# One-hots of the edge types for sixteen tiles at once, and the node features' product in eight parts, in a four-layer graph network on one core

**Profiler page.** The page is one execution under the profiler, slowest core; times in us unless marked ns, Lnnn a source line. Parts: engine busy times, 40 slices in busy tenths (PEclk is TensorE's granted clock), DMA queues, the critical chain, the costliest instruction groups (busy, mean ns, idle before and its releaser), DMA issues.

```text
span 1017.9 us, 13755 instructions
## 1 busy us (share of the span) xinstructions
PE 929.6 (91%) x5116; PEld 723.7 (71%) x5116; DVE 670.6 (66%) x1444; ACT 447.2 (44%) x793; POOL 197.4 (19%) x150
## 2 busy tenths in 40 slices
PE   4788799799996899999998599999999999999995
PEld 3555687688884677777766458888888888888862
DVE  8769875577776788888999555554555445444434
ACT  6424222444445577676766223334333333333321
POOL 1000000343435166557662000000000000000000
PEclk9977798899997999999999899999999999999998
DMA  7103112300002233333322200000000000030000
GB/s 261 42 10 130 55 55 86 146 1 1 1 1 77 74 115 116 106 113 106 124 87 89 73 16 16 11 11 22 11 11 10 11 11 11 12 135 1 1 0 21
DMA packets 26600, 55.42 MB, mean 54 GB/s; under 512 B 4422, under 2 KB 4954, under 8 KB 25374
## 3 DMA queue, kind: packets, MB, share of 16 engines
q1 hardware_dynamic: 26534, 54.55, 16.0%
HBM read 37.21 MB, written 17.33 MB: 54 GB/s over the span
## 4 chain that ended last, share of the span: by engine, by line
PE 45%; DVE 7%; ACT 1%; issue 0%; DVEq 0%
PE PS L1094 11%; PE PS L1111 6%; PE PS L1110 6%; PE PS L1109 6%; PE PS L771 4%; PE PS L772 4%; DVE MSG L1552 2%; PE PS L765 2%; PE PS L1097 1%; PE PS L1096 1%; DVE U L1544 1%; PE PS L1174 1%; PE PS L1163 1%; PE PS L1131 1%; DVE U L1539 1%; DVE U L1548 1%
## 5 line engine op out<-in xcount | busy, mean ns | idle before, releaser
L771 PE MATMUL PS<-MSG,EN 128*128 128x512 f32 x512 | 205.4, 401 | 15.1 <-DVE MSG L1552 14.3
L772 PE MATMUL PS<-MSG,EN 128*128 128x512 f32 x512 | 200.6, 392 | 0.0
L771 PEld LDWEIGHTS PS<-MSG,EN 128*128 128x128 f32 x512 | 96.6, 189 | 50.3 <-DVE MSG L1552 29.0
L772 PEld LDWEIGHTS PS<-MSG,EN 128*128 128x128 f32 x512 | 96.7, 189 | 19.4 <-issue 0.2
L726 ACT ACTIVATE MSG<-U 128x512 fp32r<-128x512 f32 x64 | 40.4, 632 | 156.1 <-DVE U L1655 156.1
L1650 DVE TENSOR_TENSOR HT<-U,HT 128x512 fp32r<-128x512 f32 x64 | 44.3, 692 | 97.8 <-ACT U L729 97.8
L1109 PE MATMUL PS<-W2S,HT 128*128 128x512 f32 x256 | 99.6, 389 | 0.0
L1110 PE MATMUL PS<-W2S,HT 128*128 128x512 f32 x256 | 99.6, 389 | 0.0
L1111 PE MATMUL PS<-W2S,HT 128*128 128x512 f32 x256 | 99.6, 389 | 0.0
L1650 DVE TENSOR_TENSOR MSG<-U,MSG 128x512 fp32r<-128x512 f32 x64 | 44.3, 692 | 82.5 <-ACT U L729 82.5
L462 POOL TENSOR_SCALAR ST<-src_row,node_col 128x512 fp32r<-128x512 uint8 x32 | 49.8, 1569 | 238.4 <-PE PS L914 173.8
(11 more groups left out here) (294 smaller groups left out, 1866.6 us busy)
## 6 DMA issues: line engine op xcount, KB each, us to landing
WN<-l_filter_w SPq DMA_DIRECT2D x64, 256.0 KB, 2.6
l_filter_w<-WN SPq DMA_DIRECT2D x32, 256.0 KB, 2.0
l_filter_w<-W2S SPq DMA_DIRECT2D x32, 256.0 KB, 2.0
L<-in_ea64T SPq DMA_DIRECT2D x32, 128.0 KB, 2.7
WN<-in_L_WT SPq DMA_DIRECT2D x2, 1024.0 KB, 6.0
LW<-in_L_W1ab SPq DMA_DIRECT2D x1, 2048.0 KB, 7.6
WN<-in_L_W SPq DMA_DIRECT2D x2, 1024.0 KB, 5.3
LW<-in_L_W SPq DMA_DIRECT2D x1, 2048.0 KB, 10.8
```

The source lines that it names most:

```text
L771: pe.matmul(o, lhsT, hi, start=start, stop=False, skip_group_check=skip)
L772: return pe.matmul(o, lhsT, lo, start=False, stop=stop, skip_group_check=skip)
```

**Timings so far.**

| what | value |
|---|---|
| time, median of 3 runs | 1020.89 us (1020.18 to 1024.14) |
| profiled execution: time, span | 1019.66 us, 1017.9 us |
| busy TensorE, VectorE, ScalarE, GpSimd | 929.6, 670.6, 447.2, 197.4 us |
| one one-hot of the types, VectorE, 8x1024 (line 1339, eight of them) | 0.735 us |
| one sum of a chunk's type terms, VectorE (line 1369, eight of them) | 0.336 us |
| digit search, exponentials and first message | 100.6 to about 187 us of the span |

**Reference program.**

```python
h = (x @ W.T).reshape(n, h_, d_)
e_src = einsum("ehd,hd->eh", h[src], a_src)
e_dst = einsum("ehd,hd->eh", h[dst], a_dst)
e = leaky_relu(e_src + e_dst, 0.2)
e = e * (1.0 + et_emb[edge_type])
e = e * edge_weight[:, None]
e_max = zeros((n, h_)).at[dst].max(e)
e = exp(e - e_max[dst])
e_sum = zeros((n, h_)).at[dst].add(e)
alpha = e / (e_sum[dst] + 1e-10)
out = zeros((n, h_, d_)).at[dst].add(h[src] * alpha[:, :, None])
```

**Patch.** The types are no longer sent as bytes through the scratch rows and turned into one-hots chunk by chunk. They are loaded at the start as a table of 128 partitions, in which partition 8a+b holds the types of tile a of each group of sixteen; one comparison with b makes the one-hots of all 64 tiles, and four matmuls with a block-diagonal table of the embeddings (`type_emb`) give the type terms of all edges. From them VectorE makes one factor for each edge and head, (1 + embedding) times edge weight. The product of the node features is cut into its eight matmuls, one behind each chunk, with its weights in another buffer that is loaded earlier, and ScalarE moves the product out after filter tile 11. The attention terms are made for the first half of the turned features as soon as that half is there. The scores of the first seven chunks get their slope and factor before the last chunk is read.

```diff
@@ -176,7 +175,9 @@
         EN16 = HT_16[:].rearrange("p (t n) -> p t n", t=T)
         DT16 = [MSG_16, flat(LW).bitcast(BF16)]
         ST16 = ST_16[:].rearrange("p (s h e) -> p s h e", s=2, h=NH)
-        T8 = EB_16[:].rearrange("p (s e) -> p s e", s=2)
+        type_1h = EB_16[:].bitcast(F32)[:, 0:E // NQ]
+        type_emb = EB_16[:].bitcast(F32)[:, E // NQ:E // NQ + NQ * HD].rearrange("p (a b) -> p a b", a=NQ)
+        type_factor = EB_16[:].bitcast(F32)[:, 0:T * HD].rearrange("p (t h) -> p t h", t=T)
         SN16 = [t[:, 0:T // 2 * N].rearrange("p (t n) -> p t n", t=T // 2) for t in (TAB_16, W2S_16)]
 
         P24 = TAB_16[:, 4 * NH * C:4 * NH * C + 3 * T * HD].rearrange(
@@ -187,13 +188,12 @@
         A_sd = u(3420, KC * 2 * HD)
         Wa = u(3484, KC, 2 * HD)
         src_neg = u(0, T)
-        idx_runs = u(128, 3, T).bitcast(I32)
+        idx_runs = u(128, 2, T).bitcast(I32)
         dis = u(400, NH)
         hW = u(1024, NH, C)
         hT = u(2048, KC, N)
         l1_t = u(2056, NH, C)
-        typ = u(0, E // 4)[0:HD].bitcast(U8)
-        l1_em = u(3072, T, HD)
+        typ = u(512, E // NQ).bitcast(I32)
         v_bits = u(512, T * HD)
         active = u(1024, T, HD)
         d_bits = u(1536, T * HD)
...
@@ -327,6 +328,8 @@
                 load(sp, a_col[:], d["a_cols"], "l1_vectors")
             if layers > 1:
                 load(sp, emb[:], d["emb"], "l1_vectors")
+            if layers > 1:
+                load(sp, typ, d["types"], "types")
             if layers > 2:
                 load(sp, Win[:], d["Win"], "l2_weights")
             if layers > 2:
@@ -361,13 +364,11 @@
                 load(sp, LW[:, 0:KC], d["L1_W"], "L1_Wn")
                 load(sp, V[:, 1], row(d["L1_gamma"]), "l1_affine")
                 load(sp, V[:, 2], row(d["L1_beta"]), "l1_affine")
-                sp.wait_ge(sem("l0_hW_ps"), 2)
-                load(sp, WN[:], d["L1_WT"], "L1_W")
+                sp.wait_ge(sem("l0_count"), 1)
+                load(sp, L1W, d["L1_WT"], "L1_W")
                 sp.wait_ge(sem("f_split"), 2)
                 rbf(0)
                 rbf(1)
-                sp.wait_ge(sem("x_done"), 1)
-                load(sp, typ, rows8[2].partition_broadcast(HD), "types")
                 rbf(2)
                 rbf(3)
                 for c in range(NCH):
@@ -446,6 +447,7 @@
                       allow_small_or_imprecise_dtypes=True).then_inc(sem("iotas"), 1)
             pool.iota(node_col[:], [[P, NH]], base=0, channel_multiplier=1,
                       allow_small_or_imprecise_dtypes=True).then_inc(sem("iotas"), 1)
+            pool.iota(part[:, 2:3].bitcast(I32), [[0, 1]], base=0, channel_multiplier=1).then_inc(sem("iotas"), 1)
             pool.iota(upper[:], [[1, NQ], [0, HD]], base=0, channel_multiplier=0,
                       allow_small_or_imprecise_dtypes=True).then_inc(sem("iotas"), 1)
 
...
@@ -591,15 +591,16 @@
                 transposed("n1", 3, hT)
                 act.wait_ge(sem("in_l2_weights"), 80)
                 filter_soft(0)
-                act.wait_ge(sem("l1_h_ps"), 1)
-                for h in range(NH):
-                    act.activation(TAB[:, 0, 0, h], bank(5 + h), ACT.Copy).then_inc(sem("l1_tab_hi"), 1)
 
                 if layers > 2:
                     act.wait_ge(sem("in_ew"), 16)
                     filter_soft(1)
                     for t in range(KP * G):
                         filter_evict(t)
+                        if t == FILTER_A[NCH] - 1:
+                            act.wait_ge(sem("l1_h_ps"), 1)
+                            for h in range(NH):
+                                act.activation(TAB[:, 0, 0, h], bank(5 + h), ACT.Copy).then_inc(sem("l1_tab_hi"), 1)
                         if t % G == G - 1 and t // G + 2 < KP:
                             filter_soft(t // G + 2)
                     act.preload_act_table_set("natural_log_exp_and_others")
...
@@ -807,6 +808,12 @@
             m.then_inc(sem("l0_deg"), 1)
             hW_part(6)
             hW_part(7)
+            if layers > 1:
+                pe.wait_ge(sem("l1_types"), 1)
+                for g in range(T // NQ):
+                    m = pe.matmul(bank(7)[:, g * NQ * HD:(g + 1) * NQ * HD], type_1h[:, g * P:(g + 1) * P],
+                                  type_emb.rearrange("p a b -> p (a b)"), start=True, stop=True)
+                m.then_inc(sem("l1_em_ps"), 1)
             for part in range(2):
                 pe.wait_ge(sem("l0_hW"), part + 1)
                 for h in range(NH):
...
@@ -858,12 +865,13 @@
             if layers > 1:
 
                 transpose_nodes("n1", Hn, 3)
-                pe.wait_ge(sem("turned"), 2 * TURNS.index("n1") + 2)
                 pe.wait_ge(sem("l1_wa"), 1)
-                for h in range(NH):
-                    for k in range(KC):
-                        m = pe.matmul(bank(2)[:, 128 + h * 2 * HD:128 + (h + 1) * 2 * HD], hT[:, k, h * P:(h + 1) * P],
-                                      Wa[:, k], start=k == 0, stop=k == KC - 1)
+                for q in range(2):
+                    pe.wait_ge(sem("turned"), 2 * TURNS.index("n1") + q + 1)
+                    for h in range(NH):
+                        for k in range(2 * q, 2 * q + 2):
+                            m = pe.matmul(bank(5 + h)[:, 0:2 * HD], hT[:, k, h * P:(h + 1) * P], Wa[:, k],
+                                          start=k == 0, stop=k == KC - 1)
                 m.then_inc(sem("l1_es_ps"), 1)
                 pe.wait_ge(sem("in_l2_weights"), 80)
                 filter_hidden(0)
@@ -883,18 +891,21 @@
                         pe.wait_ge(sem("l1a_red"), c - 2)
                     for j in range(CE // P):
                         t = c * (CE // P) + j
-                        o, o8 = spot(c % 3, j), spot(c % 3, CE // P + j)
+                        o = spot(c % 3, j)
                         for h in range(NH):
                             pe.matmul(o, ST16[:, c % 2, h, j * P:(j + 1) * P], fl(NT[:, h]),
                                       start=h == 0, stop=False)
                         for h in range(NH):
-                            pe.matmul(o, DT16[h][:, t * P:(t + 1) * P], fl(NT[:, NH + h]),
-                                      start=False, stop=h == 1)
-                        m = pe.matmul(o8, T8[:, c % 2, j * P:(j + 1) * P], fl(EMB[:]), start=True, stop=True)
+                            m = pe.matmul(o, DT16[h][:, t * P:(t + 1) * P], fl(NT[:, NH + h]),
+                                          start=False, stop=h == 1)
                     m.then_inc(sem("l1a_ps"), 1)
                     if c == 0:
                         pe.wait_ge(sem("in_L1_W"), 16)
-                        node_mm(5, hT, WN).then_inc(sem("l1_h_ps"), 1)
+                    h, k = divmod(c, KC)
+                    m = pe.matmul(bank(5 + h), hT[:, k, h * P:(h + 1) * P], L1W[:, k], start=k == 0, stop=k == KC - 1)
+                    if c == NCH - 1:
+                        m.then_inc(sem("l1_h_ps"), 1)
+                    if c == 0:
                         filter_hidden(1)
                     filter_tiles(FILTER_A[c], FILTER_A[c + 1])
 
...
@@ -1237,8 +1248,12 @@
                 return last
 
 
-            dve.wait_ge(sem("iotas"), 3)
+            dve.wait_ge(sem("iotas"), 4)
             chain(cp(node_row16[:], node_row[:]))
+            ts(part[:, 4:5].bitcast(I32), part[:, 2:3].bitcast(I32), HD - 1, None, ALU.bitwise_and)
+            chain(ts(part[:, 5:6].bitcast(I32), part[:, 2:3].bitcast(I32), 3, None, ALU.logical_shift_right))
+            chain(cp(part[:, 0:2], part[:, 4:6].bitcast(I32)))
+            chain(ts(part[:, 8:8 + NQ], node_row[:, 0:NQ], part[:, 1:2], None, ALU.is_equal))
             chain(ts(upper[:], upper[:], float(NQ), 1.0, ALU.mult, ALU.add))
             chain(ts(ident[:], node_row[:, 0:P], node_col[:, 0:1], None, ALU.is_equal))
             chain(dve.memset(mlog2[:], -LOG2))
...
@@ -1284,6 +1299,12 @@
                 e = slice(h * P, (h + 1) * P)
                 last = tt(adjT[:, h, e], f(adjT[:, h, e]), ident[:], ALU.max)
             last.then_inc(sem("l0_adj"), 1)
+            if layers > 1:
+                dve.wait_ge(sem("in_types"), 16)
+                dve.wait_ge(sem("in_l1_vectors"), 32)
+                ts(type_1h, typ, part[:, 0:1], None, ALU.is_equal)
+                tt(type_emb, part[:, 8:8 + NQ].unsqueeze(2).to_broadcast([P, NQ, HD]),
+                   emb[:].unsqueeze(1).to_broadcast([P, NQ, HD]), ALU.mult).then_inc(sem("l1_types"), 1)
             dve.wait_ge(sem("l0_deg"), 1)
             cp(rs[:, 0], bank(2)[:, 0:2 * NH:2]).then_inc(sem("rsqrt_v"), 1)
             dve.wait_ge(sem("rsqrt_y"), RSQRT.index("deg") + 1)
...
@@ -1299,13 +1320,16 @@
                 last = stt(hWs[1][:, h], hW[:, h], dis[:, h:h + 1], f(hWs[0][:, h]), ALU.mult, ALU.subtract)
             last.then_inc(sem("l0_hW"), 1)
             if layers > 1:
-                dve.wait_ge(sem("in_l1_vectors"), 32)
-                dve.wait_ge(sem("fills"), 6)
```

(76 more changed lines are left out.)

**Effect.** Change in run time: -1.1%.

The changed kernel takes 1010.17 us (median of 4 runs, 1009.98 to 1011.44); the kernel before took 1022.16 us over the 4 runs of the comparison (1020.18 to 1024.14). The ratio is 0.9888, with a 95% interval from 0.9867 to 0.9908: faster by 1.1%. The profiled execution took 1010.28 us with a span of 1008.2 us.

A forecast was written before the change was run, and what follows sets the result against it. TensorE was to bind the score stage, ending at 87.5 us; with a tail of about 1 us the digit search begins near 88.5, 12 us earlier, less 0.5 to 1 us added in front: 1009.5 us, between 1004 and 1015.

The forecast's parts named there:

- The first score at 59.0 us: Start of the second layer's score stage: first score at 59.0 instead of 62.01 us, 3.0 us gained, bounded by the hidden product.
- An added cost in front of 0.5 to 1 us: Ahead of the stage: index arithmetic, a type one-hot, four small matmuls and a 128x512 factor, charged 0.5 to 1 us.
- TensorE binds the stage: Score stage: TensorE, about 25.5 us up to the last chunk, ends at 84.5 (full clock) to 92, taken as 87.5.
- mean clock: Score stage: TensorE's old mean clock of 0.77, at which the stage would end at 92 us.
- VectorE then ceases to bind: Score stage: VectorE, busy 28.7 us from 62 to 96, loses over 7 us and no longer binds; TensorE does.
- Both the product's place and VectorE's type work count: Score stage: 8.6 us product no longer ahead of second chunk's scores; VectorE loses eight type one-hots, eight reductions, over 7 us.
- A tail of about 1 us: Behind the score stage, before the digit search: scaling the last eighth alone leaves a tail of about 1 us.
- The digit search 12 us earlier: Behind the score stage: digit search begins near 88.5 instead of 100.55 us, 12 us earlier; everything behind it shifts along.
- The way to slower: Score stage: clock stays at 0.5 throughout, some 51 us needed, time about 1030 us; same 0.06, slower 0.02.

**Why the prediction was right.**

The forecast was 1009.5 us; measured were 1010.17 us. In what follows "the stage" runs from TensorE's first score to VectorE's last sum of scores, "the tail" from there to the start of the digit search, with which the work behind the scores begins (the search for each target's greatest score). The main cause of the gain is that two engines were relieved together in the stage: VectorE lost its type one-hots and sums, and the features' product no longer stood in one piece of TensorE's time in front of the second chunk. The stage went from 35.24 to 29.80 us, and with both of these undone in the changed kernel it took 35.21 us and the kernel 1015.46 us. That 35.21 meets 35.24 so closely is chance: some 1.8 us of scaling now lie in the stage, and a wait of 1.71 us is gone from it. What else the digit search gained came from the front (the first score 3.79 us earlier) and from the tail (3.30 to 1.14 us).

- *The first score at 59.0 us, bounded by TensorE's hidden product, 3 us gained.* Right in kind: it came at 58.22 us, as that product ended. With two fills of GpSimd and a late transfer put back it came 3.15 us later, 1.1 us of it by the fills and some 1.3 us by the transfer; but that kernel as a whole took 1010.95 us in its only execution, 0.8 us more, so that what the front is worth in the end is not shown. The forecast did not name another 1.6 us on that path: before, the first type one-hot and five small instructions on the type table stood between VectorE's first one-hots and the cutting of the attention terms into pieces, on which the first score waited (59.05 to 60.66 us). What the attention terms by halves gave was not run alone.
- *An added cost in front of 0.5 to 1 us.* This term had the wrong sign. The first normalisation came 0.59 us and the first layer's mask 1.18 us earlier. The change also drops two fills of GpSimd, behind which a VectorE instruction had been held for 1.6 us; put back, they cost 1.13 us. The forecast did not look at them.
- *TensorE binds the stage, with about 25.5 us of full-clock work, and the last chunk's scores end between 84.5 and 92 us, likely at 87.5.* Right in the outcome: busy time times granted clock was 29.80 x 0.85 = 25.3 us, and the last sum began at 88.02 us, after a wait for TensorE. With some 6 us more work on VectorE in the stage (29.80 us busy where it was 23.69) the digit search came only 1.0 us later. The working is looser than the result. The forecast's own figures give 26.0 less 1.6, which is 24.4 us; they stop at 96 us, and the stage up to 97.25 us held 27.1 us, which less 1.6 is 25.5. Its "mean clock" of 0.77 counts TensorE's idle time too; the granted clock of the stage was 0.80.
- *VectorE then ceases to bind.* It did, but before it had bound the stage's end only by way of TensorE. VectorE's last sum waited 1.71 us for TensorE, which had stood 1.31 us for VectorE's one-hots and then ran at a clock of 0.50 from about 87 to 97 us. The forecast averaged over this stretch. In the changed kernel, and with either relief undone alone, TensorE did not stand and the clock stayed at 1.00 to the end of the stage; with both undone stand and fall came back.
- *Both the product's place and VectorE's type work count.* Right as a pair, and not as a sum. Undoing the product's spreading alone moved the digit search by 0.9 us and left the time as it was (1009.74 us); putting VectorE's type work back alone, as work whose results nobody uses, moved it by 1.0 us (1010.28 us); undoing both moved it by 6.0 us. Either of them brings VectorE's end down to within about 1 us of where TensorE's own end holds the stage, and the second one is then worth little. The spreading alone, in the kernel before, gave 2.8 us (1018.21 against 1021.05 us).
- *A tail of about 1 us.* It was 1.14 us. Of the 2.16 us gained there, 0.73 us are one multiplication less, by the factor made in front; 1.16 us the scaling of the first seven chunks ahead of the last sum; 0.27 us the second sum that is gone.
- *The digit search 12 us earlier, and all behind it shifts along.* It was 11.39 us earlier, and 9.7 us of that reached the end of the span. Of the 1.7 us lost, 0.5 went before the first message of L1, 0.1 in its loop and 0.8 in L2's, the rest behind. L2's stretch (from the reading of L1's messages to the statistics ahead of L3) took 269.2 us before and 270.0 us after, and 268.5 to 270.0 us over all the kernels run here, whose L2 is the same; so the 0.8 us may be mere variation, which no run here decides.
- *The way to slower, a stage at half clock throughout.* It did not come. The granted clock was 0.50 from 56 to 66 us and 1.00 from 68 to 88, with TensorE busy all that time.

That the number came within 0.7 us is in part luck. The stage took 1.3 us longer than the 28.5 us forecast for it (59.0 to 87.5), and 1.7 us were lost behind it; against that the first score came 0.8 us sooner and the 0.5 to 1 us charged in front was never paid. The forecast counts from 1020.89 us, the median known ahead of it; beside the changed kernel the median of the kernel before was 1022.16 us.

What stays open is what TensorE's 64 type matmuls are worth in the changed kernel, where TensorE binds. They were put back only beside both other undoings and with the scaling moved out of the stage, which hides their price; their spacing of 25 to 27 ns makes it 1.7 us at most, an estimate.

**What to carry to other kernels.**

A stage that two engines share ended here at the later of two sums: one engine's own work, and the other's longest wait plus its work behind that wait. Write both sums down before a change, since two changes that shorten the same one past the other engine's floor are worth little more together than either alone. To find such a pair, undo both at once: here one alone moved the stage's end by 0.9 or 0.8 us, both by 5.7 us. And look at the clock in the first sum: where the late engine made TensorE stand, 1.3 us in the kernel before, TensorE's work behind the stand ran at a granted clock of 0.50.

**What the runs showed of the hardware that was not expected.**

A fill on GpSimd held up a VectorE comparison that began beside it. GpSimd's timeline of the kernel before:

```profile
3.35 1.80 POOL L457 MEMSET EB<- 128x2048 bf16 x1
```

VectorE's timeline of the kernel before, at the same time:

```profile
3.33 1.90 DVE L1243 TENSOR_SCALAR ident<-node_row,node_col 128x128 f32<-128x128 f32 x1
```

And VectorE in the changed kernel, without that fill:

```profile
3.87 0.28 DVE L1258 TENSOR_SCALAR ident<-node_row,node_col 128x128 f32<-128x128 f32 x1
```

The same comparison takes 1.90 us beside the fill and 0.28 us without it, and it ends at 5.23 us, 0.08 us behind the fill. With the fill put back into the changed kernel it was a comparison of 128x16 that took 1.86 us, by its place and not by its size. The Trainium skill, "SBUF — State Buffer", section "Who interferes with whom", states that VectorE, in its modes that use two ports, and GpSimd contend for a shared pair of ports: whoever issues first holds it for the whole instruction, and the other is blocked. It names `tensor_scalar`, the operation of these comparisons, among those that can enter such a mode. The traces agree in the length of the block, 1.90 against 0.28 us; which of the two issued first they do not tell, since the rows start 0.02 us apart.

TensorE's granted clock fell where the engine had stood in the stage, and only there. In the kernel before it stood 1.31 us up to 86.26 us and was at 0.50 from about 87 to 97 us; with both reliefs undone it stood 1.73 us up to 82.67 us and was at 0.50 from about 84 to 90 us; with the type matmuls and the late scaling put back as well it stood 1.27 us up to 83.08 us and was at 0.50 from about 85 to 91 us. In the other five profiles TensorE did not stand there, and the clock stayed at 1.00 from its rise to the end of the stage. A stand alone, with nothing else changed, was not tried.

The small score matmuls hardly feel the clock. The first chunk's 32, at a granted clock of 0.50, took 0.87 us (58.22 to 59.09), 27 ns each; a later chunk's, at 1.00, took 0.81 us (73.23 to 74.04), 25 ns each. The Trainium skill, "TensorE: Matmul & The Clock Gate", section "Wait — 56ns, not 53.3ns?", states that matmuls start no closer than some 25 ns however narrow they are; the trace agrees at both levels of the clock.
